# Four chained layers on one core: routed blocks between the halves of the last quarter, the third layer's groups spread over the dense steps, two of its products on GpSimd

**Profiler page.** One profiled execution on the slowest core, in us unless ns is written; L12 is line 12 of the kernel. 1 busy time (PEld: TensorE's weight loads), 2 busy tenths in 40 slices (PEclk: granted clock), 3 DMA queues, 4 the chain that ended last, 5 costly groups with the idle time before them and its releaser, 6 DMA issues.

```text
span 1048.1 us, 16030 instructions
## 1 busy us (share of the span) xinstructions
PE 886.4 (85%) x4920; PEld 680.1 (65%) x4920; DVE 542.9 (52%) x1907; ACT 407.2 (39%) x884; POOL 489.6 (47%) x556
## 2 busy tenths in 40 slices
PE   8999999529999797979988968897996779999970
PEld 3555545417755576667766656896985669999970
DVE  4771755314431787576777436656422134555526
ACT  3216051317634145454534434543432134444430
POOL 3130077660542367112116775324777777554550
PEclk9999999859999988989998989999898799999995
DMA  9999001425610051000001112111322223444317
GB/s 269 208 189 248 1 28 51 120 64 146 187 53 18 21 202 33 9 1 1 2 0 42 49 47 59 49 39 51 90 77 70 64 82 114 138 131 117 104 49 240
DMA packets 112820, 90.76 MB, mean 87 GB/s; under 512 B 11274, under 2 KB 103440, under 8 KB 112484
## 3 DMA queue, kind: packets, MB, share of 16 engines
q1 hardware_dynamic: 99556, 62.58, 23.9%
q0 software_dynamic: 13184, 27.16, 8.2%
HBM read 41.18 MB, written 48.53 MB: 86 GB/s over the span
## 4 chain that ended last, share of the span: by engine, by line
PE 58%; POOL 18%; DVE 11%; issue 8%; ACT 3%; DMA 1%; DVEq 0%; POOLq 0%; SPq 0%; ACTq 0%
POOL xd_slots L566 10%; PE bank L924 9%; PE bank L912 9%; PE bank L667 5%; PE bank L872 5%; PE bank L722 4%; POOL zd_rows L575 3%; POOL xb_slots L541 3%; PE bank L828 2%; PE bank L813 2%; PE bank L800 2%; PE bank L820 2%; DVE xs L1592 2%; PE bank L676 2%; PE bank L738 2%
## 5 line engine op out<-in xcount | busy, mean ns | idle before, releaser
L1174 ACT ACTIVATE mid<-bank,mid 128x256 f32<-128x256 f32 x312 | 130.5, 470 | 205.7 <-PE bank L912 203.7
L575 POOL DMA_INDIRECT zd_rows<-mid,idx x156 | 150.5, 964 | 88.3 <-DVE mid L1583 50.8
L924 PE MATMUL bank<-early,mid 128*128 x1248 | 162.6, 287 | 31.1 <-DVE mid L1583 29.5
L924 PEld LDWEIGHTS bank<-early,mid 128*128 128x128 f32 x1248 | 154.4, 201 | 34.0 <-issue 33.9
L912 PE MATMUL bank<-mid 128*128 128x256 f32 x624 | 153.8, 391 | 0.0
L566 POOL DMA_INDIRECT xd_slots<-FB,slotD x128 | 124.2, 970 | 51.5 <-issue 37.9
L912 PEld LDWEIGHTS bank<-mid 128*128 128x128 f32 x624 | 117.6, 199 | 13.8
L1583 DVE TENSOR_TENSOR mid<-bank,early 128x256 f32<-128x256 f32 x78 | 33.1, 424 | 124.8 <-DMA zd_rows<-mid,idx 70.1
L530 POOL TENSOR_TENSOR rs<-ve,neg_half 128x8 f32<-128x8 f32 x16 | 26.4, 1648 | 121.7 <-DVEq L1519 121.5
L556 POOL DMA_INDIRECT yg<-yb_slots,slotB x64 | 62.1, 970 | 40.3 <-DMA yb_slots<-early 21.8
L872 PE MATMUL bank<-gW_sb,fs 128*128 128x128 f32 x512 | 73.6, 291 | 0.0
(11 more groups left out here) (197 smaller groups left out, 1429.8 us busy)
## 6 DMA issues: line engine op xcount, KB each, us to landing
xd_slots<-FB SPq DMA_DIRECT2D x12, 845.0 KB, 16.5
mid<-xd_slots SPq DMA_DIRECT2D x78, 130.0 KB, 2.2
xb_slots<-zeros SPq DMA_DIRECT2D x2, 2688.0 KB, 19.9
early<-xb_slots SPq DMA_DIRECT2D x42, 128.0 KB, 2.7
yb_slots<-early SPq DMA_DIRECT2D x42, 128.0 KB, 2.0
yg<-zd_rows SPq DMA_DIRECT2D x8, 512.0 KB, 4.2
out<-xs SPq DMA_DIRECT2D x16, 256.0 KB
fs<-zd_rows SPq DMA_DIRECT2D x8, 512.0 KB, 4.5
```

What stands on the lines that cost most here:

```text
L575: pool.indirect_dma_start(ZD[:, :], bass.IndirectOffsetOnAxis(ap=idx[:, j % 12, t:t + 1], axis=0), ybD[:, j % LZ, t, :], None).then_inc(z_ ...
L924: ins = mm(outer[j % 2][:, t * D:(t + 1) * D], hT[:, j % 2, k, t * P:(t + 1) * P], W2b[:, bass.ds(e, 1), k * D:(k + 1) * D].rearrange("p a ...
L1174: act.activation(hT[:, j % 2, c, :], bank[1 + c // 2][:, (c % 2) * BLK:(c % 2 + 1) * BLK], ACT.Gelu, bias=W1s[:, j % LW, H + c:H + c + 1]) ...
```

**Starting point.**

| | before |
|---|---|
| time, median of 3 (lowest, highest) | 1051.26 us (1048.68, 1054.97) |
| profiled execution: time, span | 1050.13 us, 1048.1 us |
| TensorE busy in the span | 886.4 us (85%), mean granted clock 0.928 |
| VectorE, ScalarE, GpSimd busy | 542.9, 407.2, 489.6 us |
| TensorE busy and clock, 150 to 200 us | 41.03 of 50 us, 0.90 |
| 200 to 250 us | 23.71 of 50 us, 0.76 |
| 250 to 300 us | 48.11 of 50 us, 1.00 |
| 600 to 650 us | 37.50 of 50 us, 0.87 |
| 800 to 850 us | 33.82 of 50 us, 0.84 |
| VectorE busy, 450 to 500 us | 36.20 of 50 us |
| GpSimd busy, 450 to 500, 600 to 650 us | 8.52, 36.67 of 50 us |

**Reference program.**

```python
x = x + graph_conv_twice(layernorm(x), adj)       # relu(h@w_loop + adj@(h@w_neigh) + b), twice, mean with input
x = x + top2_of_6(layernorm(x))                   # router 128-64-6; expert 128-128-128-128, relu
h = layernorm(x)                                  # third layer
x = x + concat([h, s*h, s*s*h, s*h, s*s*h, a*h, a*a*h]) @ W + b   # s: column sums of adj, a: of a softmax
x = x + top2_of_8(layernorm(x))                   # router 128-8; expert: ln scale, 128-512 gelu, 512-128
```

**Change tried.** The last quarter's nine steps are parted: its first five come ahead of the blocks B, its last four behind them, with the routing of the third quarter after the first of those four. The groups of the layer begin with that routing and then every three or four dense steps, all at shorter offsets. Buffers and banks follow: the blocks' buffers move, the last quarter of the fourth layer's features gets its own buffer, the logits and the dense bias change banks. Of the four scaled copies of a group's features GpSimd forms the two with the factors a.

```diff
@@ PLAN
-    for q in range(NQ):
-        if q == 3:
-            PLAN += [("B", 0, i) for i in range(NB + 2)]
+    for q in range(3):
         PLAN += [("A", q, i) for i in range(5)]
         if q >= 1:
             PLAN += [("R", q - 1, 0)]
         PLAN += [("A", q, i) for i in range(5, 9)]
+    PLAN += [("A", 3, i) for i in range(5)]
+    PLAN += [("B", 0, i) for i in range(NB + 2)]
+    PLAN += [("A", 3, 5), ("R", 2, 0)] + [("A", 3, i) for i in range(6, 9)]
@@ offsets and first steps of the layer's groups
-    OFF = dict(combine=0, stats=0, nb=2, apply=2, t1=3, scaled=4, graph=6, resid=8, statsd=8, nbd=10, applyd=10,
-               t2=12, logit=13, lg=15)
+    OFF = dict(combine=0, stats=0, nb=1, apply=1, t1=2, scaled=3, graph=4, resid=6, statsd=6, nbd=8, applyd=8,
+               t2=9, logit=10, lg=12)
     OFF_LAST = dict(stats=0, nb=1, apply=1, t1=2, scaled=3, graph=4, resid=5, statsd=5, nbd=7, applyd=7,
                     t2=8, logit=9, lg=10)
-    FIRST = {g: AT[("A", 3, 0)] + 1 + 3 * g for g in range(8)}
-    FIRST.update({g: AT[("Z", 0, i)] for g, i in ((8, 15), (9, 18), (10, 24), (11, 27), (12, 38), (13, 41), (14, 45))})
+    FIRST = {0: AT[("R", 2, 0)], 1: AT[("A", 3, 7)]}
+    FIRST.update({g: AT[("Z", 0, i)] for g, i in zip(range(2, 15), (0, 3, 7, 11, 15, 19, 22, 26, 30, 34, 37, 41, 45))})
     FIRST[15] = AT[("D", 0, 1)]
     for g, k in FIRST.items():
-        for name, o in (OFF if g < 12 else OFF_LAST).items():
-            place(name, g, k + o)
+        for name, o in (OFF if g < 15 else OFF_LAST).items():
+            place(name, g, k + (11 if (name, g) in (("lg", 13), ("lg", 14)) else o))
@@ buffers: blocks move from early to mid and fs, the last quarter's features get a buffer of their own
-        _, xbB, ybB, xTB, h1T, h2T, Ws = carve(early, (2 * QB * GW,), (NX, BT, D), (NY, BT, D), (2, BLK), (2, BLK),
-                                               (2, BLK), (4, EW))
+        _, xbB, ybB, xTB, h1T = carve(mid, (8 * N,), (NX, BT, D), (NY, BT, D), (2, BLK), (2, BLK))
+        h2T, Ws = carve(fs_flat, (2, BLK), (4, EW))
+        ygx = sb("ygx", [P, QT * RW])
+        yg = ygx[:, 0:4 * GW].rearrange("p (k j c d) -> p k j c d", k=2, j=2, c=NT)
+        FQ = ygx[:, :].rearrange("p (t d) -> p t d", d=RW)
+        def ftile(k, g, c):
+            if k == 1 and g >= 3 * QB:
+                return FQ[:, (g % QB) * NT + c, :]
+            return FB[:, ((4 * k + g // QB) % 3) * QT + (g % QB) * NT + c, :]
+        def logits_bank(g):
+            return bank[5] if step_of("lg", g) < AT[("D", 0, 0)] else bank[6]
@@ SyncE, load_b
                 if j == 0:
-                    sp.wait_ge(a_hp, 3 * QB)
+                    sp.wait_ge(r_hp, 2 * QB)
@@ GpSimd
+            def scaled(g):
+                if g == 0:
+                    pool.wait_ge(factors, 1)
+                pool.wait_ge(c_fT, g + 1)
+                if g >= 1:
+                    pool.wait_ge(c_gp, g)
+                else:
+                    pool.wait_ge(b_yp, NB)
+                for k, by in enumerate((a1_bc, a2_bc)):
+                    pool.tensor_tensor(fs[:, 2 + k, :], fTc[:, g % 2, :], by[:, :], ALU.mult).then_inc(c_fa, 1)
-                if kind == "B" and i == 0:
+                if (kind, p, i) == ("A", 3, 0):
                     scatter_b(1)
                 for g in units("stats", k):
                     power_c(g)
+                for g in units("scaled", k):
+                    scaled(g)
@@ TensorE
 graph_first     -                    if q == 3:
                 -                        pe.wait_ge(b_y, NB)
 graph_second    +                if (q, c) == (3, 0):
                 +                    pe.wait_ge(b_y, NB)
 z_first         -                    pe.wait_ge(a_g, G)
                 +                    pe.wait_ge(r_lg, QB * 3)
 weights_bias    -                    ins = mm(bank[5][...], cTz[...], b3_sb[:, :], start=True, stop=True)
                 +                    ins = mm(bank[4][...], cTz[...], b3_sb[:, :], start=True, stop=True)
 graph           -                pe.wait_ge(c_fs, 4 * (g + 1))
                 +                pe.wait_ge(c_fs, 2 * (g + 1))
                 +                pe.wait_ge(c_fa, 2 * (g + 1))
 logits          -                    ins = mm(bank[6][...], fTd[...], Wr_sb[:, :],
                 +                    ins = mm(logits_bank(g)[...], fTd[...], Wr_sb[:, :],
@@ ScalarE
 graph_first     -                if (q, i) == (3, 0):
                 -                    for r in range(NY):
                 -                        act.wait_ge(by_out[r], 16 * held(r, NY, NB))
 route_copy      +                if g == 2 * QB:
                 +                    for r in range(NY):
                 +                        act.wait_ge(by_out[r], 16 * held(r, NY, NB))
 normalise_d, last quarter
                 -                        act.wait_ge(d_scat[0], scat_total(0, PD))
                 +                        act.wait_ge(g_used, PB[-1][1])
@@ VectorE, scaled
-                for k, by in enumerate((s1_bc, s2_bc, a1_bc, a2_bc)):
+                for k, by in enumerate((s1_bc, s2_bc)):
                     dve.tensor_tensor(fs[:, k, :], fTc[:, g % 2, :], by[:, :], ALU.mult).then_inc(c_fs, 1)
```

More of the change, by code:

```diff
@@ L208, in program @@
         adm = sb("adm", [P, 4, NT])
-        yg = sb("yg", [P, 2, 2, NT, D])
+        ygx = sb("ygx", [P, QT * RW])
+        yg = ygx[:, 0:4 * GW].rearrange("p (k j c d) -> p k j c d", k=2, j=2, c=NT)
+        FQ = ygx[:, :].rearrange("p (t d) -> p t d", d=RW)
         fs = sb("fs", [P, 4, N])
-        yg_flat = yg[:, :, :, :, :].rearrange("p k j c d -> p (k j c d)")
+        yg_flat = ygx[:, 0:4 * GW]
         fs_flat = fs[:, :, :].rearrange("p k n -> p (k n)")
         adp = fs
+        h2T, Ws = carve(fs_flat, (2, BLK), (4, EW))
         dia = yg_flat[:, 0:NT * P].rearrange("p (c n) -> p c n", c=NT)
@@ L311, in program @@
             sem("z_" + s) for s in "p1 h1 p2 h2 yp y ctp cT bp b c".split()]
-        c_req, c_rs, c_nb, c_f, c_tp, c_fT, c_fs, c_gp, c_res = [
-            sem("c_" + s) for s in "req rs nb f tp fT fs gp res".split()]
+        c_req, c_rs, c_nb, c_f, c_tp, c_fT, c_fs, c_fa, c_gp, c_res = [
+            sem("c_" + s) for s in "req rs nb f tp fT fs fa gp res".split()]
         d_req, d_rs, d_nb, d_f, d_tp, d_fT, d_lp, d_lg = [
@@ L332, in xgroup, with fquarter @@
             return xs[:, g * GW:(g + 1) * GW]
[L334 to L340, removed]
+        def ftile(k, g, c):
+            if k == 1 and g >= 3 * QB:
+                return FQ[:, (g % QB) * NT + c, :]
+            return FB[:, ((4 * k + g // QB) % 3) * QT + (g % QB) * NT + c, :]
+        def fquarter(g):
+            if g >= 3 * QB:
+                return FQ
+            t = ((4 + g // QB) % 3) * QT
+            return FB[:, t:t + QT, :]
+        def logits_bank(g):
+            return bank[5] if step_of("lg", g) < AT[("D", 0, 0)] else bank[6]
         def part_of(g, parts):
@@ L542, in scatter_b @@
                                                 bass.IndirectOffsetOnAxis(ap=slotB[:, j, t:t + 1], axis=0),
-                                                FB[:, frow(0, t // NT, t % NT), 0:D], None).then_inc(b_scat[p], 16)
+                                                ftile(0, t // NT, t % NT)[:, 0:D], None).then_inc(b_scat[p], 16)
             def gather_b(g):
@@ L567, in scatter_d @@
                                                 bass.IndirectOffsetOnAxis(ap=slotD[:, j, t:t + 1], axis=0),
-                                                FB[:, frow(1, t // NT, t % NT), :], None).then_inc(d_scat[p], 16)
+                                                ftile(1, t // NT, t % NT), None).then_inc(d_scat[p], 16)
                         yield
@@ L636, in _ @@
             ins.then_inc(adj_sums_p, 1)
-            graphs, ranked, turned1, turned2, logits_done = [0], [0], [0], [0], [0]
+            graphs, ranked, turned1, turned2, logits_done, logits5, logits6 = [0], [0], [0], [0], [0], [0], [0]
             def ranks(nt, E):
@@ L691, in graph_first @@
                         pe.wait_ge(r_lg, QB * (q - 1))
-                    if q == 3:
-                        pe.wait_ge(b_y, NB)
                     turn(0)
@@ L719, in graph_second @@
                 pe.wait_ge(a_zfree, q * NT + (c + 1))
+                if (q, c) == (3, 0):
+                    pe.wait_ge(b_y, NB)
                 z = bank[4 + c % 2]
@@ L730, in route_turn @@
                 for c in range(NT):
-                    ins = pe.transpose(t[:, c * P:(c + 1) * P], FB[:, frow(0, g, c), 0:D], ident[:, :])
+                    ins = pe.transpose(t[:, c * P:(c + 1) * P], ftile(0, g, c)[:, 0:D], ident[:, :])
                 ins.then_inc(r_tp, 1)
@@ L806, in z_first @@
                 if u == 0:
-                    pe.wait_ge(a_g, G)
+                    pe.wait_ge(r_lg, QB * 3)
                     pe.wait_ge(a_zfree, 2 + NT * NQ)
@@ L835, in weights_turn @@
                 if n >= 1:
```

(52 more changed lines are left out.)

**Outcome.** New time over old: 1.0087, so slower.

The changed kernel takes 1060.73 us (median of 7 runs, 1059.47 to 1064.47), the kernel before 1052.86 us in the runs beside it: a ratio of 1.0087, with a 95% interval of 1.0063 to 1.0112. It is slower by about 8 us, where a gain of 29 us had been forecast.

A forecast was written before the change was run, and what follows sets the result against it. The prediction took TensorE to bound the kernel wherever the change acts, whenever its inputs are there. It subtracted 20 us for the block gap and 9 us in the dense steps from 1051 us: 1022 us, range 1004 to 1045.

The forecast's parts named there:

- the counting of the two products on GpSimd as free: Third layer's groups: two products at 2.5 us a group fit GpSimd's room; nothing counted for 1.25 us freed on VectorE.
- The other side: GpSimd's in-order products hold TensorE 3 us in each of thirteen groups, 39 us against 29, giving 1061 us; slower 0.10.
- The length of a product: Scaled products moved to GpSimd: assumed twice VectorE's time, 2.5 us a group for two.
- The first term: Block step before the last quarter: half that quarter's work fills TensorE's 25.0 us wait, winning 20 us.
- the second term: Dense steps: waits of 9.6, 7.7 and part of 19.6 us go or shrink, overlapping; 9 us net.

**Why the prediction was wrong.**

It forecast 1022 us; 1060.73 us were measured.

The step that failed was the counting of the two products on GpSimd as free. They stood in the sum at nothing, because GpSimd was thought to have room for 2.5 us a group. No row was named for that room. The table of the kernel before has GpSimd busy for 8.52 of 50 us in the middle of the dense steps, but for 36.67 of 50 us at their end, and the second figure was not weighed. From its first scatter of the fourth layer's rows to the last of their first half GpSimd is occupied almost without a gap (88.9 of 89.3 us before, 103.5 of 106.6 us after, with the issue between scatters), and the fourth layer cannot begin before that last scatter. The main cause of the slowdown is this: the two products were given to the engine that sets the start of the fourth layer. With all four products put back on VectorE and all the rest of the change kept, the kernel took 1040.76 us; the products cost about 20 us, give or take 5. On the old order, alone, they cost 16 us.

The 20 us have two parts, about equal. With the products on GpSimd for the first six groups only, among its gathers, the kernel took 1050.93 us, 10 us more than with none: TensorE waits once 9 us behind sixteen gathers, and the scatter starts 12 us later. With unused products of somewhat greater length on GpSimd in the last five groups, it took 1054.91 us, 14 us more: the scatter is longer by 12 us. With the products in the five groups between, where GpSimd has no transfers, it took 1041.25 us, within the spread of the runs of the time with none. The two parts add up to 24 for 20 us; the unused products were longer than the real ones (11.7 for 9.9 us), and the rest is within the spread of the runs.

The other side had been named with its time, 1061 us: thirteen late products of 3 us each, 39 us against the gain of 29. The time fits, and the trace seems to bear it out: TensorE waits 43.5 us ahead of the third layer's product, 0.4 us before. But with that product one step later its waits fell to 9.9 us and the time stayed, 1062.61 us. The wait then stood at the fourth layer's first block, 20.4 us. What counted was one late product, the first group's behind its sixteen gathers, since it moves the choice of rows, and GpSimd's load during the scatter; the lateness of the later ones was where that load showed. That 1061 us came so near is luck: the new order won 13 us and not 29, and the products cost 20 us and not 39.

The length of a product was right. The forecast took twice VectorE's 625 ns from the chain; the source rows of the changed kernel give GpSimd

```profile
L557 POOL TENSOR_TENSOR fs<-fTc,a_bc x32: 1251/1268/1717, 349.3 to 693.2; 128x512 f32<-128x512 f32 x32
```

and VectorE

```profile
L1539 DVE TENSOR_TENSOR fs<-fTc,s_bc x32: 677/691/1770, 340.1 to 695.0; 128x512 f32<-128x512 f32 x32
```

1268 to 691 ns, 1.84 times. The Trainium skill (GPSIMD Engine Reference, 3.1 Elementwise) has 1.96 times for a longer add; this trace is near it. What was missing was not the length but the place.

The first term was 20 of the 25.0 us for which TensorE had stood once among the blocks; half of the last quarter, put ahead of them, was to fill that gap. It was right in size: the wait became 4.2 us, and the dense steps began 29 us earlier, with one product fewer ahead of them. The row had been taken for VectorE's copies of weights; it is VectorE's taking of a block's result out of the bank, which stood behind the same root. The gain did not reach the end. The end of that path is the scatter, whose start depends on the eighth group's logits, and the new order moves them from the 27th dense step to the 32nd. With all four products on VectorE the dense steps began 34 us earlier than in the kernel before, but the scatter only 8.5 us, and it took 8.2 us longer (97.5 for 89.3), in part because more groups' roots fall into it. These two cancel. What the new order then kept, 13 us by the medians, is that the fourth layer began 3.7 us behind the last scatter where it had been 18.9 us: in the kernel before, ScalarE waited for that scatter to reuse the last groups' feature buffer, and dense steps were still to come behind it. The buffer of its own has ended that wait, and TensorE, ahead by then, stood 11.6 us for the first block; no run parts the two. Of the second term, 9 us in the dense steps, ScalarE's wait for the scatter went, but with all four products on VectorE that engine still waited 21.2 us for GpSimd's roots, for 19.6 before, and from the first dense step to the fourth layer that kernel took 314 us for 296. So the forecast's 20 us for the gap and 9 us in the dense steps could not add up: both only bring TensorE earlier to a start that GpSimd sets. The prediction followed TensorE's waits, and did not ask what would end last once they were gone.

**What to carry to other kernels.**

Before work is moved to an engine that looks idle, look at its busy time in each stretch, count the issue between its transfers as occupied, and ask whether some other engine's next stage starts with that engine's last instruction. There, as here, a microsecond can count in full, however cheap the instruction. And when a gap is closed ahead of a chain, find the event that starts the next stage, here the choice of rows in one particular group, and see whether the new order brings that forward or only the work around it.

**What the hardware showed beyond that.**

An indirect scatter of 128 rows holds GpSimd for 0.96 us, and 0.30 us of issue follow before the next: 64 of them take 80 us, of which only 64 us are told as busy. GpSimd at 37 to 41 us busy of 50 was full.

A product of half the columns takes GpSimd 0.73 us where a whole one takes 1.27 us, so 0.2 us of each does not shrink with the size.

VectorE's own products of the same size took 691 ns in the median, 686 ns in the kernel before. The median hides what the two engines cost each other, for only six of the 32 ran beside a product of GpSimd's at all. Four of these six took 1.57 to 1.77 us, where the longest had been 0.76 us before. One such pair (start us, us; two products on each engine):

```profile
513.34 2.95 POOL L557 TENSOR_TENSOR fs<-fTc,a_bc 128x512 f32<-128x512 f32 x2 [8.66 <-ACT fTc L1186]
513.59 3.25 DVE L1539 TENSOR_TENSOR fs<-fTc,s_bc 128x512 f32<-128x512 f32 x2 [0.22 <-DVE xs L1502]
```

In this pair the two products of each engine took 2.95 and 3.25 us; where they did not meet, as at 395.6 and 398.1 us, they took 2.48 us on GpSimd and 1.29 us on VectorE.
